# A transformer block on one core: the second group's weighing moved behind the first score of the last group

## The chip, the cores and the metric

One core of one Trainium2 chip runs the kernel. The metric is the device time of one execution in microseconds; a kernel's time is the median of several executions. Engines are called by their short names: PE (TensorE, matrix products; PEld its weight loads), DVE (VectorE), ACT (ScalarE), POOL (GpSimd) and SP (SyncE, which only issues DMAs here).

## The reference

The input x has 16 batches of 512 tokens of 128 channels. The first half is attention with 16 heads: queries and keys are six products each ("lines"), made of pairs of projected points and divided by their norm, values are a plain projection.

```python
q1 = (bg @ W1_q.T).reshape(B, T, H, 4); q2 = ...      # bg: a token and the one before it
q = _plucker_lines(q1, q2).transpose(0, 2, 1, 3)      # 6 products, divided by their norm
k = _plucker_lines(k1, k2).transpose(0, 2, 1, 3)
logits = einsum('bhtc,bhsc->bhts', q, k @ _J6.T) * _SCALE
attn = softmax(where(causal, logits, -inf))
o = einsum('bhts,bhsd->bhtd', attn, v)
x = layernorm(x + o @ Wo.T + bo)
x = layernorm(x + ffn(x))      # one shared expert and the best 2 of 8, by a sigmoid router
```

The change touches the attention half alone.

## The kernel before, in words

The program is written out by hand for each engine; order on an engine is the order in the code, and engines wait for each other by semaphores. It has two stages. The first runs over the 16 batches: attention, the first layer norm and the routing of each token. The second runs the experts over the sorted rows, and then sums, normalises and stores. `over_batches` calls one `body(b, par, first, last)` per batch on each engine: batch 0, three batches written out, a hardware loop of two batches per turn, and the last two.

**A batch on PE** (line 803). The 16 heads are four groups of four. The scores of a group are cut into five chunks (`logits(g, c)`, line 805, issued at L692), each one PSUM tile of 1024 columns. Two such tiles alternate, so a chunk waits until the exponential of the chunk before the last is done (`s_exp`, line 683). ACT makes the exponentials (`exps`, L1035) into `probs`, one buffer for even and one for odd groups; POOL masks the diagonal blocks (`mask`, L546). `weigh(b, par, g, blocks)` (line 697, issued at L707) multiplies the masked exponentials of a group with the values, in four blocks of keys: block 0 first waits for all masks of the group (line 701), and the last block raises `pv_done`. Then ACT copies the product out (`copy_out`, L1042).

Around this, PE's body holds everything else of a batch in a fixed order: the projection of the next batch's points (L648, L650) and values, the transposes and the projection of the output of the batch before (L732, L738, L744), the transposes and router products of the batch before that (L774, L781), and `transpose_feat` (line 662, issued at L672), which turns the next batch's features for its scores, one group of eight transposes at a time. The first group of these waits for `feat_done` and, in batches from the second on, for `logit_read` (line 858), which DVE raises at L1332, just after the features. The third and fourth wait for DVE's copies of the first and second (`copy_feat`, L1281). After the last one, `transpose_x` (L638) turns the x of the batch after the next.

**A batch on DVE** (line 1393): the line products from ACT's copy of the points (L1238), differences, squares, norms, features (L1267 to L1277), with the output's normalisation, the layer norm and the routing of earlier batches between them; then L1332, the residual and its statistics (L1298 to L1308), four feature copies (L1281), the copy of the transposed x (L1232) and the bias (L1377).

**A batch on ACT** (line 1078): it starts with the load of x two batches ahead (its queue issues that DMA, L1060), then exponentials and copies in turn. `exps(b, g, (0,))` waits for `pv_done` of the group two earlier, which used the same `probs` buffer (line 1034). `raise_weights` (L1075) scales expert weights, in the first four batches only.

**A batch on POOL** (line 568): the masks, half of the line products (L534), and the scatter of routed rows to DRAM (`dispatch`, L254). SP stores results of earlier batches.

The lines that the change moves on PE:

```python
                logits(2, 2)
                weigh(b, par, 1, (0,))
                logits(2, 3)
                weigh(b, par, 1, (1, 2, 3))
                logits(2, 4)
                if routes(b):
                    router(b - 2, par)
                logits(3, 0)
```

Of the kernel before, what the change touches and what calls it, by code (L numbers as in the profile page):

```python
# [69 lines left out]
def block_program(nc, x, W1_q, W2_q, W1_k, W2_k, Wv, bv, Wo, bo, Wr, rb, w_experts, out):  # L70
    NB = x.shape[0]
    ctx = ExitStack()
    with ctx:
# [155 lines left out]
        def routes(b):  # L229

            return not (isinstance(b, int) and b < 2)

        def sends(b):

            return not (isinstance(b, int) and b < 3)
# [391 lines left out]
        def _(pe):  # L627
# [27 lines left out]
            def project_values(c):  # L655
                pe.wait_ge(pts_read, 2 * (c + 1))
                for t in range(NT):
                    mm = pe.matmul(W0[:, t * P:(t + 1) * P], xT[:, 1 + t * P:1 + (t + 1) * P], w_allT[:, 2 * P:3 * P],
                                   start=True, stop=True)
                mm.then_inc(val_full, 1)  # L660
# [18 lines left out]
            def scores(b, par, g, chunks):  # L679
                for c in chunks:  # L680
                    n = NCHUNK * HP * b + NCHUNK * g + c
                    if not (isinstance(n, int) and n < 2):
                        pe.wait_ge(s_exp, n - 1)
                    if c == 0:
                        pe.wait_ge(featT_read, HP * b + g + 1)
                    for (j, kb), (cc, col) in PIECES.items():
                        if cc == c:
                            q = qkT[32 * j:32 * j + 32, par, g, 0, kb * P:T]
                            k = qkT[32 * j:32 * j + 32, par, g, 1, kb * P:(kb + 1) * P]
                            if (j, kb) == SECOND:  # L690
                                pe.wait_ge(mate_done, MATES * (HP * b + g + 1))
                            mm = pe.matmul(S[(g + c) % 2][:, col:col + T - kb * P], k, q, start=True, stop=True)  # L692
                            if (j, kb) in BANK_MATE.values():
                                mm.then_inc(mate_done, 1)
                    mm.then_inc(s_full, 1)

            def weigh(b, par, g, blocks):

                n = HP * b + g
                if blocks[0] == 0:  # L700
                    pe.wait_ge(masked, NMASK * (n + 1))
                    if not (isinstance(n, int) and n < 2):
                        pe.wait_ge(o_read, n - 1)
                for kb in blocks:
                    for j in range(4):
                        c, col = PIECES[(j, kb)]
                        mm = pe.matmul(O[g % 2][32 * j:32 * j + 32, kb * P:T], v_aug[:, par, kb, 4 * g + j, :],  # L707
                                       probs[:, g % 2, c, col:col + T - kb * P], start=(kb == 0), stop=(kb == NT - 1),
                                       skip_group_check=True)
                if blocks[-1] == NT - 1:  # L710
                    mm.then_inc(pv_done, 1)
# [91 lines left out]
            def body(b, par, first, last):  # L803

                def logits(g, c):
                    scores(b, par, g, (c,))

                logits(0, 0)
                if not last:
                    project_points(b + 1, 0)  # L810
                logits(0, 1)
                if not last:
                    project_points(b + 1, 1)
                logits(0, 2)
                if not first:
                    weigh(b - 1, 1 - par, 3, (0,))
                logits(0, 3)
                if not first:
                    weigh(b - 1, 1 - par, 3, (1, 2, 3))
                logits(0, 4)  # L820
                if sends(b):
                    ranks(b - 3)
                if not last:
                    project_values(b + 1)
                logits(1, 0)
                if not first:
                    transpose_out(b - 1, 0, not last)
                    transpose_out(b - 1, 1, not last)
                logits(1, 1)
                if not first:  # L830
                    transpose_out(b - 1, 2, not last)
                    transpose_out(b - 1, 3, not last)
                logits(1, 2)
                weigh(b, par, 0, (0,))
                logits(1, 3)
                weigh(b, par, 0, (1, 2, 3))
                logits(1, 4)
                if not first:
                    transpose_o(b - 1)
                logits(2, 0)  # L840
                if routes(b):
                    transpose_x1(b - 2, par, b - 2, b - 2)
                logits(2, 1)
                if not first:
                    project_out(b - 1)
                logits(2, 2)
                weigh(b, par, 1, (0,))
                logits(2, 3)
                weigh(b, par, 1, (1, 2, 3))
                logits(2, 4)  # L850
                if routes(b):
                    router(b - 2, par)
                logits(3, 0)
                if not last:
                    if first:
                        pe.wait_ge(val_read, 2)
                    if routes(b):
                        pe.wait_ge(logit_read, b - 1)
                    transpose_feat(b + 1, 0)
                logits(3, 1)  # L860
                if not last:
                    if not first:
                        pe.wait_ge(y_read, b)
                    transpose_feat(b + 1, 1)
                logits(3, 2)
                weigh(b, par, 2, (0,))
                if not last:
                    transpose_feat(b + 1, 2)
                logits(3, 3)
                weigh(b, par, 2, (1, 2, 3))  # L870
                if not last:
                    transpose_feat(b + 1, 3)
                logits(3, 4)
                if ahead(b):
                    pe.wait_ge(featT_read, HP * (b + 2))
                    transpose_x(b + 2, par)
# [136 lines left out]
        def _(act):  # L1013
# [15 lines left out]
            def exps(b, g, chunks):  # L1029
                for c in chunks:  # L1030
                    n = HP * b + g
                    act.wait_ge(s_full, NCHUNK * n + c + 1)
                    if c == 0 and not (isinstance(n, int) and n < 2):
                        act.wait_ge(pv_done, n - 1)
                    act.activation(probs[:, g % 2, c, :], S[(g + c) % 2][:, :], ACT.Exp,  # L1035
                                   scale=-SCALE / SPLIT_UP ** 2).then_inc(s_exp, 1)
# [32 lines left out]
            def raise_weights(b, k):  # L1069

                e = weights_at(b, k)
                if e is not None:
                    act.wait_ge(w2_in[e], 16)
                    act.wait_ge(w_lo, e)
                    act.activation(w_T[:, e, 0].rearrange("p k n -> p (k n)"), w_raw(e), ACT.Copy, scale=UP)\  # L1075
                        .then_inc(w_hi, 1)

            def body(b, par, first, last):
                if ahead(b):
                    load_x(b + 2, par)  # L1080
                exps(b, 0, (0,))
                if not last:
                    copy_points(b + 1, 0)
                exps(b, 0, (1,))
                if not last:
                    copy_points(b + 1, 1)
                exps(b, 0, (2, 3))
                if not first:
                    copy_out(b - 1, 3)
                exps(b, 0, (4,))  # L1090
                if not last:
                    copy_values(b + 1, 1 - par)
                exps(b, 1, (0, 1, 2, 3))
                copy_out(b, 0)
                exps(b, 1, (4,))
                if not first:
                    copy_oT(b - 1)
                exps(b, 2, (0,))
                if routes(b):
                    copy_x1T(b - 2, par)  # L1100
                exps(b, 2, (1, 2, 3))
                copy_out(b, 1)
                raise_weights(b, 1)
                exps(b, 2, (4,))
                exps(b, 3, (0, 1))
                if routes(b):
                    tanh_logits(b - 2)
                exps(b, 3, (2, 3))
                raise_weights(b, 2)
                copy_out(b, 2)  # L1110
                exps(b, 3, (4,))
                raise_weights(b, 3)
# [538 lines left out]
```

## Time and profile before

| | |
|---|---|
| median of 3 runs | 1001.65 us (998.73 to 1001.7) |
| profiled execution | 1001.79 us, span 1000.0 us from the first to the last instruction |
| busy in the span | PE 76%, DVE 70%, POOL 63%, ACT 59% |
| granted clock of PE, mean | 0.89 of 2.4 GHz |
| first stage (attention) | to about 640 us |

In the profile, a row of a timeline gives start and duration in us, the engine, the line and operation, output and inputs, how many instructions were merged, and in brackets the idle time of the engine just before with what ended it. A PEclk of 1.00 is a clock of 2.4 GHz, of 0.50 one of 1.2 GHz. A busy engine is not one at its limit: a stage is bounded by the chain of waits that runs through it.

### The profile page before, as it was taken

Reading aid. Unit: us, or ns where it says so; the run is one execution under the profiler, and the core shown is the slowest. Engines: PE = TensorE matmul, PEld = TensorE weight load, DVE = VectorE, ACT = ScalarE, POOL = GpSimd, SP = SyncE. Lnnn points to the kernel's source line nnn. Section 1 sums busy time; section 2 is a strip of 40 time slices with the busy share of each in tenths; the row PEclk is TensorE's granted clock in tenths of the full one; section 3 lists DMA queues with packets and bytes.
Section 4 is the critical chain, followed back from the end, with each engine's and each line's share of the span. In section 5 each row is a group of like instructions: output and inputs, shape, how many; then the busy total and the mean of one; then the engine's idle time right before and its main releaser. Section 6 shows DMA issues by size and latency. Waiting matters only on the chain.

```text
span 1000.0 us, 24749 instructions
## 1 busy us (share of the span) xinstructions
PE 763.2 (76%) x7672; PEld 479.8 (48%) x7673; DVE 704.8 (70%) x1842; ACT 587.8 (59%) x907; POOL 627.1 (63%) x907
## 2 busy tenths in 40 slices
PE   3478888879779779779779878677989989989300
PEld 2324534434434435434434434365777777778200
DVE  1666689778788788788787785576665665656394
ACT  0177768567567567567557567432465556556345
POOL 4155647577677677677676686642076666667594
PEclk9579989889889889889889889787999999999755
DMA  5000001011011011011011012226224334233295
GB/s 184 12 1 11 12 23 48 18 44 44 21 42 42 21 42 42 21 42 42 21 42 33 21 44 73 96 88 175 61 78 111 87 97 110 85 91 96 76 278 164
DMA packets 88398, 66.02 MB, mean 66 GB/s; under 512 B 8540, under 2 KB 78950, under 8 KB 88336
## 3 DMA queue, kind: packets, MB, share of 16 engines
q1 hardware_dynamic: 62672, 39.77, 14.1%
q0 software_dynamic: 8768, 17.07, 5.1%
q10 hardware_dynamic: 16896, 8.39, 2.9%
q8 instruction: 35, 0.57, 0.2%
q14 instruction: 27, 0.22, 0.1%
HBM read 34.50 MB, written 31.74 MB: 66 GB/s over the span
## 4 chain that ended last, share of the span: by engine, by line
PE 39%; DVE 33%; issue 12%; ACT 6%; DMA 3%; SPq 2%; POOL 2%; ACTq 1%; DVEq 1%; POOLq 0%
PE S L885 11%; PE O L707 8%; PE W L672 5%; PE O L901 5%; PE S L692 4%; PE W L648 3%; DVE prodA L1238 3%; DVE rs_a L1262 2%; ACT res L1177 2%; DVE rs_b L1261 2%; DVE x L1314 2%; DMA rows<-rows_scratch 1%; DVE feat L1271 1%; DVE rden L1289 1%; DVE rs_b L1260 1%
## 5 line engine op out<-in xcount | busy, mean ns | idle before, releaser
L1035 ACT ACTIVATE probs<-S 128x1024 f32<-128x1024 f32 x320 | 321.8, 1035 | 175.6 <-PE S L692 126.4
L546 POOL TENSOR_SCALAR_AFFINE_SELECT probs<-probs 128x256 f32<-128x256 f32 (+1 forms) x448 | 225.2, 527 | 174.5 <-ACT probs L1035 173.4
L600 POOL DMA_INDIRECT z_scratch<-y,rows x144 | 148.0, 1028 | 110.3 <-ACT y L1122 71.7
L707 PE MATMUL O<-probs,v_aug 128*32 128x512 f32 (+3 forms) x2048 | 182.0, 476 | 9.0 <-POOL probs L546 9.0
L254 POOL DMA_INDIRECT rows_scratch<-xrow,slot_i x128 | 131.3, 1026 | 42.3 <-issue 26.9
L692 PE MATMUL S<-qkT 32*128 32x512 f16 (+3 forms) x1024 | 142.1, 319 | 14.2 <-ACT probs L1035 8.0
L1551 DVE TENSOR_TENSOR hid<-hid 128x512 f16<-128x512 f32 x104 | 72.0, 693 | 101.6 <-ACT hid L1149 101.6
L1130 ACT ACTIVATE silu<-S 128x512 f32<-128x512 f32 x104 | 62.1, 597 | 124.1 <-PE S L885 118.7
L885 PE MATMUL S<-xT_rt,w_T 128*128 128x256 f16 x864 | 107.5, 274 | 16.9 <-DVE xT_rt L1508 8.5
L672 PE MATMUL W<-ident,feat 128*128 128x128 f16 x512 | 52.9, 267 | 70.1 <-DVE rt_logit L1332 57.1
L901 PE MATMUL O<-w_T,hid 128*128 (+1 forms) x1248 | 97.7, 224 | 9.5 <-DVE hid L1551 8.0
L885 PEld LDWEIGHTS S<-xT_rt,w_T 128*128 x864 | 78.9, 98 | 31.7 <-issue 20.5
L707 PEld LDWEIGHTS O<-probs,v_aug 128*32 128x32 f32 x2048 | 55.2, 113 | 79.7 <-issue 57.9
L901 PEld LDWEIGHTS O<-w_T,hid 128*128 128x128 f16 x1248 | 79.9, 99 | 26.2 <-issue 9.1
L692 PEld LDWEIGHTS S<-qkT 32*128 32x128 f16 x1024 | 38.9, 93 | 110.3 <-issue 42.9
L672 PEld LDWEIGHTS W<-ident,feat 128*128 128x128 f16 x512 | 39.5, 120 | 106.4 <-DVE rt_logit L1332 61.0
L1281 DVE COPY qkT<-W 128x1024 f16<-128x1024 f16 x64 | 42.7, 685 | 52.0 <-PE W L672 52.0
L1528 DVE SCALAR_TENSOR_TENSOR hid<-silu,S 128x512 f32<-128x512 f32 x104 | 70.8, 680 | 0.0
L1149 ACT CAST hid<-hid 128x512 f16<-128x512 f32 x104 | 63.5, 610 | 6.4 <-DVE hid L1528 6.4
L1238 DVE TENSOR_TENSOR prodA<-p 128x192 f32<-128x192 f32 (+2 forms) x96 | 48.2, 588 | 26.9 <-ACT p L1020 26.9
L534 POOL TENSOR_TENSOR prodB<-p 128x192 f32<-128x192 f32 (+2 forms) x96 | 54.9, 606 | 15.2 <-ACT p L1020 14.8
L885 PE MATMUL S<-xT_sh,w_T 128*128 128x256 f16 x384 | 51.8, 289 | 5.8 <-DMA x_in<-x_scratch 5.8
(156 smaller groups left out, 1182.4 us busy)
## 6 DMA issues: line engine op xcount, KB each, us to landing
rows<-rows_scratch SPq DMA_DIRECT2D x72, 130.0 KB, 2.3
z<-z_scratch SPq DMA_DIRECT2D x32, 256.0 KB, 4.2
x_in<-in_L_attn_x ACTq DMA_DIRECT2D x16, 256.0 KB, 2.8
x_scratch<-x SPq DMA_DIRECT2D x16, 256.0 KB, 2.3
x1T_scratch<-x1T SPq DMA_DIRECT2D x16, 256.0 KB, 2.1
xT_sh<-x1T_scratch SPq DMA_DIRECT2D x16, 256.0 KB, 3.0
x_in<-x_scratch SPq DMA_DIRECT2D x16, 256.0 KB, 3.8
out<-res ACTq DMA_DIRECT2D x16, 256.0 KB, 2.9
```

Source lines behind the costliest of these rows:

```text
L254: pool.indirect_dma_start(out=rows_dram, in_=xrow[:, par, t, k, :], in_offset=None, out_offset=bass.IndirectOffsetOnAxis(ap=slot_i[:, par, ...
L546: pool.affine_select(out=v, in_=v, compare_op=ALU.is_ge, fill=0.0, base=0, pattern=[[0, v.shape[1]], [1, P]], channel_multiplier=-1).then_ ...
L600: pool.indirect_dma_start(out=z_dram, in_=y[:, q, a, :], in_offset=None, out_offset=bass.IndirectOffsetOnAxis(ap=rows[:, q, a, P + 1:P + 2 ...
L672: mm = pe.transpose(w[:, s, t * P:(t + 1) * P], feat[:, first:first + 4, :].rearrange("p h f -> p (h f)"), ident16[:, :])
L692: mm = pe.matmul(S[(g + c) % 2][:, col:col + T - kb * P], k, q, start=True, stop=True)
L707: mm = pe.matmul(O[g % 2][32 * j:32 * j + 32, kb * P:T], v_aug[:, par, kb, 4 * g + j, :], probs[:, g % 2, c, col:col + T - kb * P], start= ...
L885: mm = pe.matmul(S[r % 2][:, k * UNIT:(k + 1) * UNIT], weights(e, w, k), xT[:, a, :], start=(n == 0), stop=(n == 2))
L901: mm = pe.matmul(O[par][:, a * P:(a + 1) * P], hid16[:, par, h, k * UNIT + a * P:k * UNIT + (a + 1) * P], weights(e, w, 4 + k), start=(n = ...
L1035: act.activation(probs[:, g % 2, c, :], S[(g + c) % 2][:, :], ACT.Exp, scale=-SCALE / SPLIT_UP ** 2).then_inc(s_exp, 1)
L1238: ins = dve.tensor_tensor(dst, many, one, ALU.mult)
L1528: dve.scalar_tensor_tensor(out=hid[:, par, :], in0=silu[:, par, :], scalar=H_UP / UP ** 2, in1=S[par][:, 2 * UNIT:4 * UNIT], op0=ALU.mult, ...
L1551: dve.tensor_tensor(hid16[:, par, 1, :], hid[:, par, :], hid16[:, par, 0, :], ALU.subtract)\
```

## The change

On PE, the whole weighing of group 1 (four blocks) leaves its two places between the scores of group 2. It is issued in one piece behind the first score of group 3, ahead of the wait for the next batch's features. On ACT, the last exponential of group 2, the weight scaling and the first exponential of group 3 now come ahead of the copy of group 1's product.

```diff
@@ PE, body @@
                 logits(2, 2)
-                weigh(b, par, 1, (0,))
                 logits(2, 3)
-                weigh(b, par, 1, (1, 2, 3))
                 logits(2, 4)
                 if routes(b):
                     router(b - 2, par)
                 logits(3, 0)
+                weigh(b, par, 1, (0, 1, 2, 3))
                 if not last:
                     if first:
                         pe.wait_ge(val_read, 2)
@@ ACT, body @@
                 exps(b, 2, (0,))
                 if routes(b):
                     copy_x1T(b - 2, par)
-                exps(b, 2, (1, 2, 3))
+                exps(b, 2, (1, 2, 3, 4))
+                raise_weights(b, 1)
+                exps(b, 3, (0,))
                 copy_out(b, 1)
-                raise_weights(b, 1)
-                exps(b, 2, (4,))
-                exps(b, 3, (0, 1))
+                exps(b, 3, (1,))
                 if routes(b):
                     tanh_logits(b - 2)
                 exps(b, 3, (2, 3))
```

## Rows read from the trace of the kernel before

**Rows 1.** The page's groups of instructions: busy, mean ns, then idle before and releaser.

```profile
L672 PE MATMUL W<-ident,feat 128*128 128x128 f16 x512 | 52.9, 267 | 70.1 <-DVE rt_logit L1332 57.1
```

**Rows 2.** The waits of the whole span: total us, times, longest us.

```profile
PE W L672 <- DVE rt_logit L1332: 57.1, 13, 4.8
```

**Rows 3.** Timeline of PE in one batch of the loop, 321 to 336 us.

```profile
321.46 1.07 PE L707 MATMUL O<-probs,v_aug 128*32 128x512 f32 x8
...
322.88 1.50 PE L707 MATMUL O<-probs,v_aug 128*32 128x384 f32 x24
...
325.29 0.39 PE L692 MATMUL S<-qkT 32*128 32x512 f16 x2
330.21 1.03 PE L672 MATMUL W<-ident,feat 128*128 128x128 f16 x8 [4.54 <-DVE rt_logit L1332]
...
333.22 1.88 PE L707 MATMUL O<-probs,v_aug 128*32 128x512 f32 x8
335.04 0.62 PE L672 MATMUL W<-ident,feat 128*128 128x128 f16 x8
```

**Rows 4.** The chain that ended last, pieces of the same batch: start, us, what.

```profile
307.14 0.07 DVE prodA L1238
...
330.06 0.11 DVE rt_logit L1332
...
344.65 0.06 DVE prodA L1238
```

**Rows 5.** Windows: length, busy us (instructions) by engine, PE's clock, DMA share, GB/s.

```profile
307.14:330.21 23.07, 17.48 (x195) 8.91 (x192) 21.80 (x51) 17.15 (x20) 20.24 (x33) 0.95 0.12 40
292.72:330.21 37.49, 31.03 (x305) 16.20 (x306) 30.70 (x83) 24.89 (x30) 27.16 (x44) 0.91 0.11 35
328.09:334.92 6.83, 4.71 (x30) 1.98 (x30) 5.50 (x17) 2.17 (x3) 4.87 (x9) 0.50 0.09 29
365.64:372.46 6.82, 4.43 (x30) 1.98 (x30) 5.76 (x17) 2.17 (x3) 4.85 (x8) 0.50 0.09 29
515.82:526.06 10.24, 7.76 (x54) 3.37 (x58) 6.54 (x18) 3.19 (x4) 5.66 (x10) 0.50 0.06 20
136.94:143.77 6.83, 5.04 (x32) 2.14 (x33) 5.77 (x18) 3.02 (x4) 2.40 (x5) 0.50 0.00 0
113.05:116.47 3.42, 3.42 (x12) 2.41 (x11) 0.00 (x0) 2.59 (x3) 0.76 (x2) 0.50 0.28 81
```

**Rows 6.** Timelines of ACT, POOL and DVE, 319 to 333 us, and one row at 534.

```profile
321.44 2.90 ACT L1035 ACTIVATE probs<-S 128x1024 f32<-128x1024 f32 x3
...
331.83 1.02 ACT L1035 ACTIVATE probs<-S 128x1024 f32<-128x1024 f32 x1 [4.88 <-PE S L692]
...
319.37 1.50 POOL L546 TENSOR_SCALAR_AFFINE_SELECT probs<-probs 128x256 f32<-128x256 f32 x3
...
332.20 0.43 POOL L546 TENSOR_SCALAR_AFFINE_SELECT probs<-probs 128x256 f32<-128x256 f32 x1
...
332.57 1.28 DVE L1281 COPY qkT<-W 128x1024 f16<-128x1024 f16 x2
...
534.09 2.47 DVE L1238 TENSOR_TENSOR prodA<-p 128x192 f32<-128x192 f32 x5 [0.55 <-ACT p L1020]
```

**Rows 7.** Timeline of PE around the feature transposes of batches 0, 1 and 2.

```profile
72.11 0.39 PE L692 MATMUL S<-qkT 32*128 32x512 f16 x2 [1.02 <-ACT probs L1035]
...
102.93 0.62 PE L672 MATMUL W<-ident,feat 128*128 128x128 f16 x8 [0.38 <-DVE feat L1277]
104.11 0.39 PE L692 MATMUL S<-qkT 32*128 32x512 f16 x2 [0.57 <-ACT probs L1035]
104.44 0.62 PE L672 MATMUL W<-ident,feat 128*128 128x128 f16 x8
...
106.35 0.62 PE L672 MATMUL W<-ident,feat 128*128 128x128 f16 x8
...
138.73 1.03 PE L672 MATMUL W<-ident,feat 128*128 128x128 f16 x8 [2.87 <-DVE rt_logit L1332]
```

## The prediction

> **What bounds the kernel now.** I read the page first, then the waits of TensorE (PE), then one batch of the loop on every engine, then PE's clock in chosen stretches. The page shows no engine full, and the feature transposes (L672) carry the largest idle time of any PE matmul line, 70.1 us [rows 1]. The waits say what it is: 13 times, 57.1 us in all, PE stands still until VectorE (DVE) has executed L1332 [rows 2]. These are the feature transposes of batches 2 to 14. In the batch I take as the pattern, PE issues the score of group 3, chunk 0, at 325.29, and starts the transposes at 330.21 after 4.54 us of nothing [rows 3]. The chain of waits runs on DVE from the line products at 307.14 to L1332 at 330.06, without one step on PE [rows 4], and DVE is busy 21.80 of these 23.07 us [rows 5]. So in a batch of the loop the start of the transposes (I call it T0) is set by DVE; after T0 the chain is on PE until the points of the next batch are projected, copied, and DVE can start again at 344.65 [rows 4]. A batch is those two halves; the one that ends at this T0 took 37.49 us [rows 5].
>
> The second thing to see is the clock. In the stall it falls from 2.4 to 1.2 GHz: at 328.09, and it is back at 334.92, 4.71 us after T0 [rows 5]. The same operations show it: the first weighing block behind T0 takes 1.88 us, the one before the stall 1.07 [rows 3].
>
> **The change, part by part.** Profiled execution: 1001.79 us, span 1000.0; the median of the three runs is 1001.65, so a saving counts from either alike.
>
> 1. Weighing of group 1 taken out from between the scores of group 2. It costs PE 1.07 and 1.50 us there, about 2.5 with their overlap [rows 3]. What stands behind it cannot come 2.5 us earlier: a score waits for the exponential two chunks back, and ScalarE (ACT) makes those at about 0.97 us each, back to back from 321.44 (2.90 us for three) [rows 6]. They end at 322.4, 323.4 and 324.3. So chunks 3 and 4 of group 2 are scored from 322.4 and 323.4, and chunk 0 of group 3 from about 324.4 (now 325.29). The gain of this part is 0.9 us of PE's place, and PE gets two new waits on ACT, of about 0.9 and 0.6 us, that the weighing covers today.
>
> 2. The weighing behind score 0 of group 3: 324.8 to 327.3. Its masks are long made (POOL ends group 1's at 320.87 [rows 6]) and group 0's product has been copied out, so it waits for nothing. The stall shrinks from 4.54 to about 2.9 us. It saves nothing by itself, as T0 stays where DVE puts it; 2.9 us of stall is the cover, and a weighing that grew by more than that would move T0.
>
> 3. ACT's order. The exponential of group 3, chunk 0, needs the probabilities buffer that the weighing reads, so it now runs at 327.4 to 328.4 instead of 326.0, and the copy of group 1's product behind it, to 329.0. ACT is idle for 4.88 us up to 331.83 [rows 6]; cost nil. POOL masks that chunk only at 332.20, after its scatter DMAs [rows 6], so nobody behind it is late. The weight scaling (L1075) of the four first batches moves with it, in the same idle time. No DMA is added or moved: SP's and POOL's programs are untouched, and the load of x on ACT's queue keeps its place at the next batch's start. POOL's masks of group 2 are queued behind its scatters and stay, so DVE's stretched operations beside them stay too: I price the DVE half at zero.
>
> 4. The batches that aren't set by DVE. In batch 0, PE itself sets T0, and the score behind it, at 72.11, waits 1.02 us for ACT [rows 7]. That wait can go, since the last exponential of group 2 no longer stands behind the copy of the product; T0 itself may come somewhat later, as 2.5 us of weighing then fill today's waits less well. Gain between 0 and 1.02; I take the middle, 0.5. In batch 1, PE idles only 0.38 us before T0 (102.93) and 0.57 behind it [rows 7]: of the 2.5 us, 0.9 come back by part 1 and 0.38 fit into the idle time, so T0 moves by 1.2; the 0.57 goes, and 0.6 us are lost. The two cancel. In the last batch there is no T0, and POOL's masks and scatters hold the order: zero.
>
> 5. The clock behind T0: the only term that can pay. Today from T0 to the third group of transposes 4.83 us pass (330.21 to 335.04) [rows 3]. At full clock, by batch 1, the same steps take 0.62 + 0.33 + 1.91 = 2.86 us: the eight transposes at 102.93, then from the score at 104.11 to 104.44, and from there to the third transposes at 106.35 [rows 7]. They can't use all of it: the third transposes need DVE's first feature copy, which starts at 332.57 behind the residual's statistics and, at half of 1.28 us [rows 6], lets them go at T0 + 3.0. Upper end: 4.83 - 3.0 = 1.83 us per batch. Lower end: the row nearest in length. Batch 2 has a stall of 2.87 us today, and its clock was down for 6.83 us too, until 143.77, 5.04 us behind its T0 of 138.73 [rows 5, 7]. By that row the shorter stall saves nothing, and loses 0.3.
> What differs from that row is what lies ahead of the stall: there a score, the small router matmuls and a score; after the change, 2.5 us of dense weighing. I therefore expect the fall to come later than today's 2.4 us into the stall, at or just behind T0, where PE has work. For a fall into running work the rows have a price: the clock stays down 3.42 us (113.05 to 116.47, PE busy throughout) instead of 6.83 [rows 5]. Half of 3.42 is 1.71 us of delay, of which the 0.14 us in which full-clock PE would only wait for the feature copy absorbs its part: 1.57 lost, so 1.83 - 1.57 = 0.26 saved per batch. As batches get shorter they move against the falls, which today come 37.55 us apart (328.09, 365.64 [rows 5]), as far as the batches themselves; so I expect some batches to pass without a fall, at 1.83 each. I take 3 of 13 so, 9 at 0.26, one at zero.
>
> Sum: 3 x 1.83 + 9 x 0.26 = 7.8 us, and nothing from the other parts. 1001.7 - 7.8 gives about **994 us**.
>
> **The rivals.**
> a. *No change.* The stall that is left, about 2.9 us, lets the clock fall as the 2.87 us one did, and it is up again 4.7 to 5 us behind T0. For: the length of that stall, and that moving the weighing opens two waits ahead of it. Time 1001.7, between 999 and 1004. The Trainium skill (TensorE: Matmul & The Clock Gate, section A second HAM failure mode: psum-queue depth-cycling) says that short idles between groups of matmuls, if frequent, are enough to make the clock swing. By that rule the dense weighing doesn't help, since the two new waits and the stall follow each other closely, and the sum would be nil; the row of batch 2 agrees with it.
> b. *The clock stays up.* PE's work right ahead of the stall is enough, and no fall comes: 13 x 1.83 = 23.8 us, 978 us. Against: a stall of 2.87 us had its fall.
> c. *Slower.* The fall still comes inside the stall, but the stall now starts 1.6 us later, so a slow stretch of unchanged length ends later behind T0. It decides where the rise lies more than 4.7 us behind T0. The price of a late rise is on record: in the batch at 518.30 the clock was down until 526.06, 7.76 us behind T0 [rows 5], and the line products followed 15.79 us after T0 (534.09 [rows 6]) instead of 14.44 (344.65 less 330.21): 1.35 us. At 0.4 to 1.35 us in 13 batches it gives 1007 to 1019. Against: a batch that gets longer shifts its next stall against the falls, which should end such a row of batches.
> d. *The change doesn't do what it says:* the weighing runs past T0. It would need 2.9 us more; at half clock (1.88 us for the first block instead of 1.07) it ends near 329.2, still ahead. I give it no chance of its own.
>
> **How the numbers follow.** Forecast (short slow stretches, some missing; 988 to 998) 0.46; a 0.24; b 0.12; c 0.18. A measurement of this kernel can tell about 0.3% (3 us) from no change. Faster is the forecast and b: 0.58; same 0.24; slower 0.18. The range runs from 980, just short of b's full gain, to 1009, where the mild part of c lies: it holds the forecast, a, half of b and a third of c, 0.82 in all. The likeliest case's own range is 988 to 998.
>
> **What would show it right or wrong.** Right: PE's waits show L1332 with some 35 to 40 us in 13 waits instead of 57.1; new waits of scores on ACT; in the chain a batch still goes DVE, then PE; stretches at 1.2 GHz of about 3.4 us in most batches, beginning at or behind T0; T0 to line products 14.2 us in these and 12.6 where no fall comes, against 14.44; line products to T0 still about 23.1. Wrong: slow stretches still of 6.8 us (a), none (b), or a rise 5 us or more behind T0 (c); or a DVE half that changes by more than 0.3 us, which would mean that POOL's masks meet other DVE operations than I assumed.

## The result, and the profile after

The changed kernel takes 987.62 us (median of 10 runs, 982.4 to 991.99) against 1001.52 for the kernel before (10 runs): 0.9859 of its time, 95% interval 0.9825 to 0.9893. The profiled execution took 989.0 us, span 987.2. The forecast was faster, 994.0 us, between 980 and 1009; its likeliest case alone was 988 to 998, and the measured time lies just below that.

The page of the changed kernel (its lines behind the two edits stand one lower: L1331 is the L1332 of before, L1237 the L1238, L1034 the exponential):

```profile
span 987.2 us, 24749 instructions
...
PE 762.3 (77%) x7672; PEld 477.2 (48%) x7673; DVE 707.5 (72%) x1842; ACT 585.6 (59%) x907; POOL 627.7 (64%) x907
...
L672 PE MATMUL W<-ident,feat 128*128 128x128 f16 x512 | 46.8, 246 | 38.7 <-DVE rt_logit L1331 24.1
```

The idle time ahead of the feature transposes fell from 70.1 to 38.7 us, and the transposes themselves, 512 as before, are busy 46.8 us instead of 52.9 [rows 1]: the same instructions ran at a higher clock. The waits of the changed kernel (total us, times, longest), and behind them the same wait of the scores in the kernel before:

```profile
PE S L692 <- ACT probs L1034: 27.9, 40, 1.2
PE W L672 <- DVE rt_logit L1331: 24.1, 13, 3.5
...
PE S L692 <- ACT probs L1035: 8.0, 11, 1.3
```

PE still waits 13 times for L1331, 24.1 us in all instead of 57.1 [rows 2], and its scores now wait for ACT's exponentials 40 times, 27.9 us, where they waited 11 times, 8.0 us. PE's timeline in one batch of the loop (start us, us, instruction, idle before it and what ended that):

```profile
318.78 0.39 PE L692 MATMUL S<-qkT 32*128 32x384 f16 x4 [1.04 <-ACT probs L1034]
319.69 0.65 PE L692 MATMUL S<-qkT 32*128 32x256 f16 x4 [0.53 <-ACT probs L1034]
320.28 0.46 PE L781 MATMUL W<-wr_T,x1T 128*128 128x8 f16 x12
320.69 0.39 PE L692 MATMUL S<-qkT 32*128 32x512 f16 x2
321.00 3.82 PE L707 MATMUL O<-probs,v_aug 128*32 128x512 f32 x32
325.68 0.62 PE L672 MATMUL W<-ident,feat 128*128 128x128 f16 x8 [0.85 <-DVE rt_logit L1331]
326.23 0.39 PE L692 MATMUL S<-qkT 32*128 32x512 f16 x2
326.55 0.62 PE L672 MATMUL W<-ident,feat 128*128 128x128 f16 x8
327.10 0.39 PE L692 MATMUL S<-qkT 32*128 32x384 f16 x4
327.42 1.06 PE L707 MATMUL O<-probs,v_aug 128*32 128x512 f32 x8
328.54 0.62 PE L672 MATMUL W<-ident,feat 128*128 128x128 f16 x8
```

The two new waits for ACT are there, 1.04 and 0.53 us. The weighing, 32 matmuls in one piece, takes 3.82 us where some 2.5 were expected [rows 3], because the clock is down in it; it fills the stall up to 0.85 us. Behind T0 (325.68) the clock is up: the transposes take 0.62 us, not 1.03, the weighing block 1.06, not 1.88, and the third transposes follow 2.86 us after T0 instead of 4.83 [rows 3].

Windows of the changed kernel (length, busy us of PE, PEld, DVE, ACT, POOL, PE's clock, DMA share, GB/s). A slow stretch is one in which the clock is 0.50. The first two are the halves of this batch, line products to T0 and T0 to the next line products, the third the slow stretch in it; then two other batches, each with its half behind T0 and its slow stretch:

```profile
303.36:325.68 22.32, 18.90 (x196) 9.46 (x192) 21.05 (x51) 16.31 (x19) 19.47 (x33) 0.92 0.13 41
325.68:338.16 12.48, 11.68 (x114) 6.57 (x114) 8.78 (x33) 8.39 (x13) 7.03 (x12) 1.00 0.10 32
321.74:325.16 3.42, 3.09 (x28) 1.09 (x20) 3.22 (x6) 0.23 (x1) 3.11 (x5) 0.50 0.12 39
361.53:375.42 13.89, 13.01 (x114) 6.98 (x114) 9.24 (x32) 7.74 (x11) 6.85 (x12) 0.88 0.09 28
362.70:366.12 3.42, 3.42 (x24) 1.15 (x22) 2.62 (x9) 1.98 (x3) 2.36 (x5) 0.50 0.11 39
288.34:303.36 15.02, 14.14 (x114) 7.64 (x114) 8.89 (x33) 7.74 (x11) 6.92 (x12) 0.80 0.09 26
287.61:294.44 6.83, 6.10 (x40) 2.88 (x42) 4.28 (x16) 2.17 (x3) 3.84 (x7) 0.50 0.06 20
```

What counts is where the slow stretch lies. Inside the weighing, ahead of T0, it costs the second half nothing: 12.48 us. From 1.17 us behind T0, 3.42 us long: 13.89. From the stall until 6.1 us behind T0, 6.83 long: 15.02. The pattern batch of before had 14.44.

**Where the time came from.** The span cut at two starts of the feature transposes, those that turn the features of batches 2 and 15. Each is issued in PE's body of the batch before, so the first, T0(2) below, is the T0 at 102.93 that the prediction counts to batch 1 [rows 7]:

| stretch | before | after |
|---|---|---|
| start to T0 of batch 2 | 102.9 | 105.9 |
| T0 of batch 2 to T0 of batch 15 | 492.0 | 476.4 |
| T0 of batch 15 to the end | 405.1 | 404.9 |

The middle part, the loop and its neighbours, gained 15.6 us. The 13 stretches from T0 to the next line products in it sum up, for the kernel before, to:

```profile
sum 192.20, PE 179.20 PEld 96.99 DVE 117.94 ACT 104.99 POOL 85.90; mean PE 13.78 PEld 7.46 DVE 9.07 ACT 8.08 POOL 6.61
```

and for the changed one:

```profile
sum 176.90, PE 162.47 PEld 89.78 DVE 119.03 ACT 106.31 POOL 86.15; mean PE 12.50 PEld 6.91 DVE 9.16 ACT 8.18 POOL 6.63
```

15.3 of the 15.6 us lie here, and PE's busy time falls by 16.7 us for unchanged work, while DVE, ACT and POOL are busy as long as before. The other half, line products to T0, keeps its mean: 23.06 before, 23.04 after. Of the 13 halves behind T0, none of before was free of a slow stretch, one held a short one (3.4 us) and 12 a longer one (4.4 us or more); after, 6 are free (12.5 to 13.1 us; two of them hold the last 0.1 and 0.8 us of a stretch that began ahead of T0), 5 hold a short one (13.5 to 13.9) and 2 a longer one (15.0 and 15.4).

### The profile page after: what moved, and what is told of

Read it like the earlier page. It is cut to its first block, busy times and chain, and to the rows that moved or that the text cites. A ratio compares the mean times of both kernels' runs of the same rounds, so it can differ in the third digit from the quotient of the medians.

```text
span 987.2 us, 24749 instructions
## 1 busy us (share of the span) xinstructions
PE 762.3 (77%) x7672; PEld 477.2 (48%) x7673; DVE 707.5 (72%) x1842; ACT 585.6 (59%) x907; POOL 627.7 (64%) x907
## 4 chain that ended last, share of the span: by engine, by line
PE 37%; DVE 35%; issue 12%; ACT 7%; DMA 3%; POOL 3%; SPq 2%; ACTq 1%; DVEq 1%; POOLq 0%
PE S L884 11%; PE O L707 7%; PE O L900 5%; PE W L672 4%; PE S L692 3%; PE W L648 3%; DVE prodA L1237 3%; DVE rs_a L1261 3%; ACT res L1176 2%; DVE x L1313 2%; DVE rs_b L1260 2%; ACT probs L1034 2%; DVE feat L1270 1%; DVE rden L1288 1%; DVE rs_b L1259 1%
## 5 line engine op out<-in xcount | busy, mean ns | idle before, releaser
L1034 ACT ACTIVATE probs<-S 128x1024 f32<-128x1024 f32 x320 | 322.1, 1039 | 173.3 <-PE S L692 74.7
L707 PE MATMUL O<-probs,v_aug 128*32 128x512 f32 (+3 forms) x2048 | 192.2, 506 | 5.8 <-POOL probs L546 5.8
L692 PE MATMUL S<-qkT 32*128 32x512 f16 (+3 forms) x1024 | 139.9, 313 | 33.8 <-ACT probs L1034 27.9
L707 PEld LDWEIGHTS O<-probs,v_aug 128*32 128x32 f32 x2048 | 61.2, 120 | 94.9 <-issue 75.9
L692 PEld LDWEIGHTS S<-qkT 32*128 32x128 f16 x1024 | 38.8, 92 | 119.8 <-ACT probs L1034 52.4
L672 PE MATMUL W<-ident,feat 128*128 128x128 f16 x512 | 46.8, 246 | 38.7 <-DVE rt_logit L1331 24.1
L672 PEld LDWEIGHTS W<-ident,feat 128*128 128x128 f16 x512 | 34.8, 110 | 70.4 <-DVE rt_logit L1331 28.2
L1237 DVE TENSOR_TENSOR prodA<-p 128x192 f32<-128x192 f32 (+2 forms) x96 | 48.1, 585 | 24.2 <-ACT p L1019 24.2
L534 POOL TENSOR_TENSOR prodB<-p 128x192 f32<-128x192 f32 (+2 forms) x96 | 54.8, 606 | 12.9 <-ACT p L1019 12.3
```

The source lines that it names most:

```text
L672: mm = pe.transpose(w[:, s, t * P:(t + 1) * P], feat[:, first:first + 4, :].rearrange("p h f -> p (h f)"), ident16[:, :])
L1237: ins = dve.tensor_tensor(dst, many, one, ALU.mult)
```

## The experiments

Every kernel was timed against the kernel before on the same chip. "Half 1" is the mean from line products to T0, "half 2" from T0 to the next line products, "stall" PE's mean idle time ahead of the 13 T0s with which these halves 2 begin, all over the 13 halves of each kind in the cut above; "free / short / longer" counts the halves 2 by their time at the lower clock: at most 1.1 us, 3.4 to 3.9 us, and 4.3 us or more; "T0(2)" is the start of the transposes of batch 2's features. These columns come from one profiled execution of each kernel, whose time lies up to 4.5 us from the median beside it. Half 1 differs from kernel to kernel by some tenths of a us also where T0 is set by DVE; why isn't shown.

| kernel | median us | ratio, 95% | half 1 | half 2 | stall | free / short / longer | T0(2) |
|---|---|---|---|---|---|---|---|
| before | 1001.5 | 1 | 23.06 | 14.78 | 4.05 | 0 / 1 / 12 | 102.9 |
| the change | 987.6 | 0.986 (0.983 to 0.989) | 23.04 | 13.61 | 1.60 | 6 / 5 / 2 | 105.9 |
| the change again | 991.5 | 0.991 (0.987 to 0.994) | 23.12 | 13.79 | 1.81 | 6 / 3 / 4 | 105.6 |
| ACT's order alone | 999.7 | 0.999 (0.997 to 1.001) | 22.80 | 14.65 | 3.83 | 1 / 0 / 12 | 103.8 |
| PE's move alone | 991.2 | 0.991 (0.988 to 0.994) | 22.56 | 13.57 | 0.54 | 10 / 2 / 1 | 111.9 |
| weighed at both places | 983.6 | 0.984 (0.982 to 0.987) | 22.74 | 13.42 | 1.68 | 6 / 7 / 0 | 107.7 |
| three blocks left out | 1004.5 | 1.004 (1.001 to 1.007) | 22.99 | 15.04 | 4.86 | 0 / 0 / 13 | 105.1 |
| weighed twice in the stall | 997.9 | 0.995 (0.992 to 0.998) | 24.28 | 12.59 | 0.10 | 12 / 1 / 0 | 113.5 |
| block 0 left at the old place | 996.6 | 0.997 (0.996 to 0.999) | 22.81 | 14.39 | 3.15 | 2 / 3 / 8 | 105.2 |
| projection moved too | 991.3 | 0.990 (0.987 to 0.992) | 23.25 | 13.15 | 0.05 | 11 / 2 / 0 | 109.7 |
| change from batch 2 on | 989.6 | 0.988 (0.984 to 0.991) | 22.97 | 13.96 | 1.72 | 5 / 3 / 5 | 103.0 |
| both places from batch 2 on | 992.3 | 0.989 (0.984 to 0.993) | 22.95 | 13.47 | 1.83 | 6 / 6 / 1 | 106.5 |
| the same, block 0 once more | 985.8 | 0.983 (0.981 to 0.986) | 23.08 | 13.02 | 1.20 | 13 / 0 / 0 | 107.7 |
| the same, last batch too | 977.2 | 0.977 (0.974 to 0.979) | 22.99 | 13.26 | 1.09 | 10 / 3 / 0 | 102.6 |

### Which half of the change pays

**ACT's order alone**, with the weighing where it was. Edit on ACT, and nothing on PE:

```diff
-                exps(b, 2, (1, 2, 3))
-                copy_out(b, 1)
-                raise_weights(b, 1)
-                exps(b, 2, (4,))
-                exps(b, 3, (0, 1))
+                exps(b, 2, (1, 2, 3, 4))
+                raise_weights(b, 1)
+                exps(b, 3, (0,))
+                copy_out(b, 1)
+                exps(b, 3, (1,))
```

> ACT's new order alone, PE's order as before. Theory (what pays is PE's clock behind the feature transposes): PE's order keeps the 4.5 us stall, its clock still falls in it and is back about 4.7 us behind T0, so no gain: 999 to 1004, T0 to line products 14.3 to 14.5. Rival (the earlier exponentials, with ACT freed from waiting for the weighing, are what pays): most of the 13.9 us, so below 992.

Measured: 0.9992, interval across 1. Its waits:

```profile
PE W L672 <- DVE rt_logit L1332: 54.2, 13, 4.9
```

and one batch, line products to T0, then to the next line products:

```profile
305.15:327.43 22.28, 17.49 (x196) 8.92 (x192) 21.01 (x51) 17.07 (x20) 19.40 (x33) 0.97 0.13 41
327.43:342.28 14.85, 14.10 (x114) 7.61 (x114) 8.77 (x32) 7.73 (x11) 7.07 (x12) 0.81 0.09 27
```

The stall and the slow half behind it are those of before. ACT's order by itself does not pay.

**PE's move alone**, with ACT's old order:

```diff
                 logits(2, 2)
-                weigh(b, par, 1, (0,))
                 logits(2, 3)
-                weigh(b, par, 1, (1, 2, 3))
                 logits(2, 4)
...
                 logits(3, 0)
+                weigh(b, par, 1, (0, 1, 2, 3))
```

> The weighing moved on PE, ACT's order as before: the copy of group 1's product, now late, stands ahead of the last exponential of group 2. Theory (clock): the stall is filled just as in the change, so most of the gain, 985 to 994; some is lost where POOL gets the last mask of group 2 late and the next weighing waits for it. Rival (ACT's order pays): no gain or slower, 1000 or more.

Measured: 0.9906. PE's timeline in a batch of the loop, and ahead of that a score of an early batch:

```profile
74.78 0.39 PE L692 MATMUL S<-qkT 32*128 32x512 f16 x2 [1.82 <-ACT probs L1034]
...
327.86 4.05 PE L707 MATMUL O<-probs,v_aug 128*32 128x512 f32 x32
332.68 0.62 PE L672 MATMUL W<-ident,feat 128*128 128x128 f16 x8 [0.76 <-DVE rt_logit L1331]
```

Half 2 is 13.57 us, like the change's 13.61, and half 1 is 0.5 us shorter: from T0(2) to the T0 of batch 15 it takes 469.6 us against 476.4 of the change. The gain of the loop is that of PE's move. But T0(2) came at 111.9, the latest but one of the table; the score at 74.78 waits 1.82 us, as an exponential stands behind the copy of a product that is now made later. In batches whose T0 is set by PE, this is what ACT's new order is there for. One profile stands for this, so its size is not sure, and the interval, 0.988 to 0.994, overlaps that of the change.

### The filled stall, or the emptied scores

The change takes 2.5 us of PE's work from between the scores and puts it into the stall. Two kernels do one of the two alone.

**Weighed at both places**: the old place stays, and the same product is made a second time in the stall. Against the change:

```diff
                 logits(2, 2)
+                weigh(b, par, 1, (0,))
                 logits(2, 3)
+                weigh(b, par, 1, (1, 2, 3), False)
                 logits(2, 4)
```

The last argument leaves `pv_done` to the second weighing, which stands behind score 0 of group 3 as in the change; ACT has the change's order.

> Group 1's weighing at its old place between the scores and again at the new place; ACT in the new order. Nothing is taken out from between the scores, only the stall is filled. Theory (clock): the filling is the cause, so a gain of at least the change's, 975 to 990. Rival (taking the weighing out from between the scores, where scores and exponentials then run without it, is the cause): no gain, 1000 or more.

PE's timeline:

```profile
319.16 0.39 PE L692 MATMUL S<-qkT 32*128 32x384 f16 x4
319.48 1.50 PE L707 MATMUL O<-probs,v_aug 128*32 128x384 f32 x24
320.92 0.65 PE L692 MATMUL S<-qkT 32*128 32x256 f16 x4
...
322.21 2.36 PE L707 MATMUL O<-probs,v_aug 128*32 128x512 f32 x32
326.05 0.62 PE L672 MATMUL W<-ident,feat 128*128 128x128 f16 x8 [1.48 <-DVE rt_logit L1333]
```

Measured: 0.9842, with more work than either kernel. Two things are to be seen. The scores of group 2 wait for nothing here, since the weighing covers the exponentials again (8 such waits in the whole run, 6.4 us); and no slow stretch lies ahead of T0 in any of the 13 batches: the weighing in the stall takes 2.36 us, not 3.82.

**Three blocks left out**: the order of before, with blocks 1 to 3 of group 1's weighing missing, so that PE has less to do between the scores and nothing new in the stall.

```diff
                 logits(2, 2)
-                weigh(b, par, 1, (0,))
+                weigh(b, par, 1, (0,), True)
                 logits(2, 3)
-                weigh(b, par, 1, (1, 2, 3))
                 logits(2, 4)
```

The last argument ends the product with this block and raises `pv_done`.

> The kernel before with three of the four blocks of group 1's weighing left out (so that group's product lacks the keys of blocks 1 to 3): 1.4 us less work for PE between the scores of every batch, nothing put into the stall. Theory (PE's clock behind the feature transposes is what counts, and PE's work ahead of them is hidden): no gain, 998 to 1004, T0 to line products 14.3 to 14.9, the stall longer. Rival (PE's work between the scores is on the path): 16 x 1.4 us less, about 980.

Its waits:

```profile
PE W L672 <- DVE rt_logit L1331: 67.8, 13, 5.8
```

and a window from T0 to the line products:

```profile
332.82:347.42 14.60, 13.88 (x114) 7.39 (x114) 9.00 (x33) 7.74 (x11) 6.90 (x12) 0.82 0.09 27
```

Measured: 1.0039 (1.0011 to 1.0067). With less work PE only waits longer, 67.8 us instead of 57.1 [rows 2], and not one half 2 is free; its profile is of an execution 4.5 us above the median. So work added in the stall pays, and work taken from between the scores does not.

### How much filling, and which

**Weighed twice in the stall**: more of the same.

```diff
                 logits(3, 0)
+                if not last:
+                    weigh(b, par, 1, (0, 1, 2, 3), False)
                 weigh(b, par, 1, (0, 1, 2, 3))
```

> The change, with group 1's weighing computed twice in a row in the stall (the second time over the first, the same values), except in the last batch. 2.5 us more work for PE in every batch. Theory (clock): batches set by DVE have room for it, the clock stays at 2.4 GHz behind T0 in more batches, so faster than the change: T0 to line products 12.5 to 13.1 in most batches, 978 to 986 in all, with batches 0 and 1 some 2 us slower each. Rival (less PE work ahead of T0 is what pays, the second weighing takes it back): 995 to 1005.

PE's timeline:

```profile
328.14 7.21 PE L707 MATMUL O<-probs,v_aug 128*32 128x512 f32 x64
335.28 0.62 PE L672 MATMUL W<-ident,feat 128*128 128x128 f16 x8
```

and the two halves of that batch:

```profile
310.17:335.28 25.11, 22.56 (x228) 10.73 (x224) 22.99 (x60) 15.62 (x18) 21.29 (x34) 0.86 0.13 41
335.28:347.64 12.36, 11.61 (x118) 6.57 (x114) 6.98 (x23) 9.03 (x13) 5.20 (x10) 1.00 0.08 23
```

The expected total was missed: 997.9. Half 2 does what it should, 12.36 us at full clock. But the 64 matmuls run at half clock for most of their time, 7.21 us for what takes 4.7 at full clock (2.36 twice), and push T0: half 1 is 25.11 us here, 24.28 in the mean. The cover that the prediction named in its second step, a weighing that outgrows the stall, is used up. The start loses besides: T0(2) comes at 113.5, 10.6 us later than before.

**Block 0 left at the old place**, blocks 1 to 3 in the stall: less of it. Against the change:

```diff
                 logits(2, 2)
+                weigh(b, par, 1, (0,))
...
                 logits(3, 0)
-                weigh(b, par, 1, (0, 1, 2, 3))
+                weigh(b, par, 1, (1, 2, 3))
```

> The change with block 0 of group 1's weighing left at its old place; only blocks 1 to 3 (1.5 us) go into the stall. Theory (what counts is how much of the stall PE's work fills up to T0): a stall of some 3 us stays behind full-clock work, in most batches the clock falls at its end or behind T0 as in batch 2 of the kernel before, so less than the change's gain: 990 to 998. Rival (any part of the move makes PE's order better): the whole gain, 984 to 990.

PE's timeline:

```profile
324.12 0.78 PE L672 MATMUL W<-ident,feat 128*128 128x128 f16 x8 [3.15 <-DVE rt_logit L1332]
...
326.88 1.94 PE L707 MATMUL O<-probs,v_aug 128*32 128x512 f32 x8
```

Measured: 0.9972, as expected. A stall of 3.15 us is left, and the clock falls 0.3 us behind T0: the next block takes 1.94 us, not the 1.06 of the changed kernel's pattern batch. Only two halves of 13 are free.

**Projection moved too**: the output projection of the batch before goes into the stall as well. Against the change:

```diff
-                if not first:
+                if last:
                     project_out(b - 1)
...
                 weigh(b, par, 1, (0, 1, 2, 3))
+                if not first and not last:
+                    project_out(b - 1)
```

> The change, with the output projection (1.16 us) moved behind the weighing in the stall as well, except in the last batch. Theory (filling the stall with real work): where the weighing runs at half clock the stall that is left is 0.5 to 1.4 us, so the projection may push the transposes by up to 0.7 us in those; where the weighing runs at full clock it fills. Between 980 and 992, so no clear difference from the change. Rival (any filling pays): 978 or less.

PE's timeline:

```profile
326.99 3.60 PE L707 MATMUL O<-probs,v_aug 128*32 128x512 f32 x32
330.52 1.16 PE L744 MATMUL W<-w_oT,oT 128*128 128x128 f32 x8
331.51 0.61 PE L672 MATMUL W<-ident,feat 128*128 128x128 f16 x8
```

The stall is gone and half 2 is 13.15 us, but half 1 grows to 23.25, and T0(2) comes at 109.7. At 0.990 (0.987 to 0.992) it can't be told from the change.

### The start, and the best version

**Change from batch 2 on**: the first two batches, in which DVE does not set T0 or hardly does [rows 7], keep the old order on both engines. On PE, and likewise on ACT:

```diff
                 logits(2, 2)
+                if not routes(b):
+                    weigh(b, par, 1, (0,))
                 logits(2, 3)
+                if not routes(b):
+                    weigh(b, par, 1, (1, 2, 3))
...
                 logits(3, 0)
-                weigh(b, par, 1, (0, 1, 2, 3))
+                if routes(b):
+                    weigh(b, par, 1, (0, 1, 2, 3))
```

> The change from batch 2 on; batches 0 and 1 keep the old order on PE and ACT. Theory: those two are set by PE, where the move costs some 3 us by the trace of the change (feature transposes of batch 2 at 105.9 instead of 102.9), so 983 to 986, ratio about 0.983. Rival (the start is paid back later, since DVE sets the pace): no difference from the change, ratio 0.986.

Measured: 989.6, not the 983 to 986 that were expected. T0(2) is 103.0, as before; but the loop gained less here (half 2 13.96). Kernels that run the old order in the first batches have T0(2) anywhere from 102.6 to 107.7 in one profile each, but that scatter comes from batch 0. From the line products of batch 1 to T0(2) all of them take 17.5 to 17.6 us, and the change 20.8 in both of its profiles. PE's timeline there in the changed kernel:

```profile
101.45 4.50 PE L707 MATMUL O<-probs,v_aug 128*32 128x512 f32 x32
105.88 0.99 PE L672 MATMUL W<-ident,feat 128*128 128x128 f16 x8
```

The weighing runs at the lower clock, 4.50 us for 2.36, and the transposes follow it without a wait: the stall of before was only 0.38 us here [rows 7], too short to hide it. So the change does lose 3.2 us ahead of T0(2). That keeping the old order there pays in the total isn't shown (989.6 against 987.6 and 991.5).

**Both places from batch 2 on** (the old order in batches 0, 1 and the last), **the same with block 0 once more** in the stall, and **the same, last batch too**, where the last batch also weighs at both places. The edit of the last one, against the order of before, on PE (ACT has the change's order from batch 2 on):

```diff
                 logits(2, 2)
                 weigh(b, par, 1, (0,))
                 logits(2, 3)
-                weigh(b, par, 1, (1, 2, 3))
+                weigh(b, par, 1, (1, 2, 3), not routes(b))
...
                 logits(3, 0)
+                if routes(b):
+                    if not last:
+                        weigh(b, par, 1, (0,), False)
+                    weigh(b, par, 1, (0, 1, 2, 3))
```

> Group 1's weighing at its old place and a second time in the stall, from batch 2 on; batches 0, 1 and the last one keep the old order. Theory: the filled stall's gain of the variant with both places, without what that lost in the first two batches (transposes of batch 2 at 107.7 instead of 102.9): 977 to 982. Rival (no gain at the start): 983.6 again.

> As the variant with both places from batch 2 on, with block 0 of the weighing computed once more in the stall (1.07 us). Theory (clock): the stall left, 1.5 to 2.4 us, shrinks to 0.4 to 1.3, no fall comes any more, T0 to line products 12.5 to 13.1 in all batches of the loop: 970 to 977. Rival (stall length isn't what lets the clock fall): falls as often as without it, 977 to 983.

> Weighing at its old place and again in the stall with block 0 once more, from batch 2 on, the last batch now too (without the extra block); batches 0 and 1 in the old order. Theory: no fall in the loop as in the variant with more filling, T0 to line products 12.5 to 13.1, and the last batch's product in the new place saves some 2.5 us from its feature transposes to the second stage (116 instead of 119): 978 to 984, faster than the change. Rival (what the loop gains is given back in the second stage): 984 to 988.

The first missed its number, 992.3, with T0(2) at 106.5 and 410.3 us from the last T0 to the end; the second, 985.8, has the loop that was expected, but not the total. A window over the loop of the second:

```profile
88.50:586.70 498.20, 443.84 (x4755) 229.44 (x4757) 425.54 (x1109) 350.37 (x424) 363.65 (x585) 1.00 0.11 34
```

498 us without one fall of the clock, and 4755 matmuls in them; in the same window the kernel before has

```profile
88.50:586.70 498.20, 417.11 (x4048) 218.20 (x4047) 403.58 (x1066) 337.54 (x406) 347.25 (x559) 0.91 0.10 32
```

4048 matmuls at 0.91. What the total lacked was lost outside the loop: T0(2) at 107.7, and 409.6 us from the last T0 to the end, where the change has 404.9. The third takes 977.2 us, 0.9767 (0.9744 to 0.9791), the fastest of all; T0(2) 102.6 and 404.9 us to the end. Its PE timeline:

```profile
318.15 3.22 PE L707 MATMUL O<-probs,v_aug 128*32 128x512 f32 x40
322.73 0.62 PE L672 MATMUL W<-ident,feat 128*128 128x128 f16 x8 [1.36 <-DVE rt_logit L1343]
```

It has 40 matmuls in the stall, at full clock, and 1.36 us left. That the last batch's form makes the difference between these two isn't shown: the way from the last T0 into the second stage was no shorter in it (39.0 us against 38.8), and the difference lies in the second stage itself. Why that end varies from 402 to 410 us from kernel to kernel stays open.

**The change again**, timed a second time:

> The change once more, beside the next two on the same chip: 982 to 992, ratio about 0.986. In its trace again three kinds of batches by the clock behind T0 (none, one slow stretch of 3.4 us, about 6 us), at 12.5 to 13.1, 13.5 to 13.9 and about 15 us from T0 to the line products.

991.5, 0.9906 (0.9871 to 0.9942): the gain is there, but smaller. The ratio lies a little above the first interval, 0.9825 to 0.9893; the two intervals overlap.

## Why the prediction was right, and where it wasn't

**Steps 1 and 2** held in their mechanism. The waits on ACT were forecast at 0.9 and 0.6 us and came as 1.04 and 0.53; score 0 of group 3 follows the line products after 17.33 us (303.36 to 320.69) instead of 18.15, a gain of 0.82 for the 0.9 forecast. T0 stayed where DVE puts it, half 1 at 23.04 us for 23.06. The stall came out at 1.9 us in the mean of the 13 waits (24.1 us, where 35 to 40 were forecast), not 2.9, because the weighing mostly ran at the lower clock (below).

**Step 3** was right for the loop: in the changed kernel ACT stands idle for 3.46 us until the weighing is done, makes that exponential and then copies, in the order that was forecast, and T0 does not move. ACT's timeline of the changed kernel:

```profile
324.93 1.02 ACT L1034 ACTIVATE probs<-S 128x1024 f32<-128x1024 f32 x1 [3.46 <-PE O L707]
325.86 0.58 ACT L1041 COPY oT_raw<-O 128x512 f32<-128x512 f32 x1
```

**Step 4**, nil, missed in batch 1. There T0 was to move by 1.2 us, reckoned with a weighing at full clock; it came 3.2 us later behind the line products (20.8 us for 17.6), in both profiles of the change, because the weighing took 4.50 us there. T0(2) itself was 3.0 and 2.7 us later than before; behind it this batch's half 2 was 1.9 us shorter, which is counted in step 5. What batch 0 adds scatters too much in one profile each to be read.

**Step 5** was the term that pays, as forecast, and it was mis-sized: 7.8 us predicted, 15.3 measured. Three parts of it missed. The place of the fall: it was put "at or just behind T0"; but in nine of the 13 batches a slow stretch lay ahead of T0, in the moved weighing itself. There it costs nothing, as the weighing's longer time only fills the stall. In four of the nine the clock then stayed up behind T0; in the other five, such as the one at 361.53, a second, short stretch began 1.0 to 1.8 us behind it. Together 6 halves were free instead of 3, at 1.4 to 2.0 us each against 14.44 (the third transposes came 2.86 us behind T0 in the pattern batch, not 3.0). The price of a short stretch behind T0: 0.26 us saved per batch were forecast, 0.5 to 1.0 measured (14.44 less 13.9 to 13.5). And the base: the pattern batch's 14.44 us stood for all, while the mean of before was 14.78, 4.5 us more over the 13. Two batches lost 0.6 and 1.0 us, as in rival c. The sum: 9.2 of the free halves, 3.1 of the short ones, less 1.5, and 4.5 for the base, is the 15.3 measured. The second profile of the change has 13.79 us in place of 13.61, 12.9 us in all, and four longer halves. That the time still lay in the stated range is in part luck: the early falls, which the working did not have, and the base added to the gain, and the start took 3.0 us of it back.

**The rivals.** No change (a) did not come: by its row, batch 2 with its stall of 2.87 us, every half behind T0 would have stayed slow. As to the falls it had a point. With the new waits of 1.04 and 0.53 us, slow stretches come before the stall; in the four kernels that weigh in full at both places, whose scores wait as seldom as before (8 to 11 times, 6 to 8 us), there is none ahead of any T0 in the 13 batches. The Trainium skill (TensorE: Matmul & The Clock Gate, section A second HAM failure mode: psum-queue depth-cycling) says that in another kernel frequent short idles between groups of matmuls made the clock swing; as to the falls, the traces agree with it. The nil of rival a still did not follow, since these falls lie in work that has slack. The clock staying up (b) came behind T0 in 6 batches of 13, and in all 13 of the kernel that puts more into the stall and keeps the scores dense. A late rise (c) came in two batches and not as the rule.

That the clock behind T0 carries the gain is shown: filling alone gives it, emptying alone (three of the four blocks) does not, and half 2 with its count of free batches goes with the filling. That it is the two waits for ACT that bring the fall forward is an inference: the kernels without these waits differ also in the matmuls that stand there. Why some batches have a second stretch behind T0 and others none stays open.

## What to carry to other kernels

Where an engine's clock falls with its idling, a stall off the critical path is not free: price the work right behind it at the lower clock, and fill the stall with work that has slack, its own or even repeated. Fill it to just short of the moment at which the other engine is ready, and reckon the filling at the clock at which it will run: here 64 matmuls behind scores that wait ran mostly at the lower clock and past that moment, while 40 behind dense scores ran at the full clock and ended in time. Where there is next to no stall, as in batch 1, nothing hides the work that is moved: it cost 3.2 us ahead of T0. Take the mean over all batches for the base of such a term, not the batch that was read.

## What the runs showed of the hardware that was not expected

A slow stretch is no loss where it falls into work with slack: the weighing took 3.82 us instead of 2.36, and the half behind it became the shortest of the run (12.48).

Extra matmuls made the kernel faster: with both places and block 0 once more, 0.983 of the time, and 4755 matmuls in 498 us at a clock of 1.00, against 4048 at 0.91.

A batch can look as long as before for another reason: 37.49 us before, with a slow stretch that reaches 4.7 us behind T0, and 37.47 with the weighing made twice in the stall (25.11 and 12.36), with the slow stretch ahead of it. In that kernel half 1 was 25.0 to 25.2 us long with 6.8 us at the lower clock in it, and 23.5 to 24.0 with 3.4.
